# Attention steps placed between the products of the first eight gate and up units

**Profiler page.** The page is one execution under the profiler, slowest core; times in us unless marked ns, Lnnn a source line. Parts: engine busy times, 40 slices in busy tenths (PEclk is TensorE's granted clock), DMA queues, the critical chain, the costliest instruction groups (busy, mean ns, idle before and its releaser), DMA issues.

```text
span 2652.6 us, 36952 instructions; the slowest of 8 cores (2644.7 to 2652.6 us)
## 1 busy us (share of the span) xinstructions
PE 2530.6 (95%) x12579; PEld 1175.2 (44%) x12579; DVE 1735.9 (65%) x2188; ACT 984.3 (37%) x1296; POOL 81.4 (3%) x146
## 2 busy tenths in 40 slices
PE   2999997999999999999989999799999999999998
PEld 1444444444444444444444444444444444444444
DVE  5776447567775577777675554655777656777766
ACT  4233344243444443342222233623434444443321
POOL 0000000000001000000000000000000010000000
PEclk9999998999999999999999999999999999999999
DMA  7334202422226522237742221043222464222465
GB/s 176 127 144 158 80 17 89 182 96 83 93 92 147 143 94 82 82 109 248 249 154 96 80 80 64 17 159 143 85 91 80 131 145 122 80 82 94 169 220 198
DMA packets 72052, 317.08 MB, mean 120 GB/s; under 512 B 5241, under 2 KB 38064, under 8 KB 40128
## 3 DMA queue, kind: packets, MB, share of 16 engines
q0 software_dynamic: 19776, 155.33, 18.2%
q1 hardware_dynamic: 51456, 155.20, 17.4%
q10 hardware_dynamic: 640, 4.19, 0.6%
HBM read 190.97 MB, written 54.53 MB: 93 GB/s over the span
## 4 chain that ended last, share of the span: by engine, by line
PE 86%; DVE 5%; ACT 4%; issue 3%; DMA 1%; DVEq 0%; ACTq 0%; SPq 0%
PE pq L525 44%; PE pb L525 38%; ACT raw L1019 3%; DMA xbuf<-x 1%; DVE snap L788 1%; PE pb L613 1%; PE pb L692 1%; DVE o_n L998 1%; PE pb L611 1%; PE pb L626 0%; PE pq L682 0%; PE pb L704 0%; DVE bn L885 0%; DVE wdf L741 0%; ACT xn_b L1161 0%
## 5 line engine op out<-in xcount | busy, mean ns | idle before, releaser
L525 PE MATMUL pq<-X,wdf 128*128 128x512 bf16 x3264 | 731.0, 379 | 0.0
L525 PEld LDWEIGHTS pq<-X,wdf 128*128 128x128 bf16 x3264 | 316.1, 98 | 384.7 <-issue 9.1
L525 PE MATMUL pb<-X,wdf 128*128 128x512 bf16 x2176 | 483.9, 379 | 0.5 <-ACT snap L1059 0.5
L739 DVE TENSOR_TENSOR wdf<-raw 128x3072 bf16<-128x3072 bf16 (+2 forms) x184 | 341.6, 1857 | 3.0 <-DMA raw<-wd 1.4
L525 PEld LDWEIGHTS pb<-X,wdf 128*128 128x128 bf16 x2176 | 210.8, 98 | 257.4 <-issue 7.0
L1019 ACT ACTIVATE raw<-raw,zp_t 128x2048 bf16<-128x2048 bf16 (+2 forms) x120 | 259.5, 2163 | 0.0
L525 PE MATMUL pq<-X,raw 128*128 128x512 bf16 x1088 | 249.0, 382 | 8.6 <-DVE X L923 8.4
L525 PE MATMUL pb<-X,raw 128*128 128x512 bf16 x1088 | 245.8, 379 | 7.7 <-ACT raw L1019 7.7
L756 DVE TENSOR_TENSOR snap<-snap,snap 128x512 f32<-128x512 f32 x184 | 127.5, 693 | 170.9 <-ACT snap L1069 165.7
L741 DVE TENSOR_TENSOR wdf<-raw 128x2048 bf16<-128x2048 bf16 (+2 forms) x184 | 237.1, 1289 | 0.0
L525 PE MATMUL pq<-act,wdf 128*128 128x512 bf16 x1056 | 234.1, 379 | 0.0
(11 more groups left out here) (162 smaller groups left out, 2306.2 us busy)
## 6 DMA issues: line engine op xcount, KB each, us to landing
raw<-wg POOLq DMA_DIRECT2D x44, 1024.0 KB, 5.0
raw<-wu POOLq DMA_DIRECT2D x44, 1024.0 KB, 5.0
raw<-wd POOLq DMA_DIRECT2D x16, 1536.0 KB, 8.6
raw<-wd POOLq DMA_DIRECT2D x16, 1280.0 KB, 8.8
raw<-wq SPq DMA_DIRECT2D x16, 1024.0 KB, 5.6
raw<-wk SPq DMA_DIRECT2D x16, 1024.0 KB, 5.1
raw<-wv SPq DMA_DIRECT2D x16, 1024.0 KB, 5.0
raw<-wo SPq DMA_DIRECT2D x16, 1024.0 KB, 5.0
```

What stands on the lines that cost most here:

```text
L525: ins = e.matmul(bank[un.u % 2], weights(un, k, j), operand(un, name, j), start=(first and j == 0), stop=(j == un.nj - 1), skip_group_chec ...
L739: e.tensor_tensor(view(df, 0, [[n, 3], [1, n]]), view(raw, 0, [[n, 3], [1, n]]), view(raw, 3 * n, [[0, 3], [1, n]]), ALU.subtract).then_in ...
```

**Timings so far.**

| | before |
|---|---|
| time, median of 3 runs | 2655.82 us (2654.29 to 2656.28) |
| the profiled execution: its time, its span on the slowest core | 2654.36 us, 2652.6 us |
| TensorE (PE) busy | 2530.6 us, 95% |
| VectorE (DVE) busy | 1735.9 us, 65% |
| ScalarE (ACT) busy | 984.3 us, 37% |
| GpSimd (POOL) busy | 81.4 us, 3% |
| granted TensorE clock, mean of core 6 | 0.991 |

**Reference program.**

```python
xn = _layernorm(x)                                  # no scale, no bias
q, k, v = (xn @ Wq.T), (xn @ Wk.T), (xn @ Wv.T)     # (B, S, 16, 128), RoPE on q and k
scores = einsum('bshd,bstd->bsht', q, k) / sqrt(128)
attn = einsum('bsht,bstd->bshd', softmax(scores), v)
gate = silu(xn @ ((wq_gate - 128) * s_gate).T)      # 5632 wide
up = xn @ ((wq_up - 128) * s_up).T
y = x + attn @ Wo.T + (gate * up) @ ((wq_down - 128) * s_down).T
```

**Modification.**

- The order of units: 24 for Q, K and V, then the first four pairs of gate and up, then Wo, then the other pairs as before.
- The 32 batches of attention no longer have a stage. Steps of them stand at five places in each of the first seven gate and up units, 34 steps in use; all eight of these units use one set of banks, as the other holds the attention.
- The sums of attention's output, which Wo needs, go from VectorE to GpSimd: five sums of 128 x 1024 for each quarter of the batches, in its queue between the loads of the 8-bit weights.
- ScalarE and VectorE have their parts of a step (two copies; a reciprocal and a multiplication) at five places of the same units.
- The rows of the first chunk have eight places instead of four; all loads are issued before the first weights.
- SBUF is laid out anew, so that some loads and differences wait for other things than before (below: at the end of the fa units, and at the last load of rows for the second chunk).

```diff
+AHEAD = 4
         for g in range(NG):
             for j in range(GP[g]):
+                if g == 0 and j == AHEAD:
+                    for op in range(8):
+                        un = unit("wo", c, 8)
+                        un.op = op
                 for kind in ("gate", "up"):
...
-    xbuf = [at("xbuf", [128, 2048], F32, (56 + 8 * k) * KB) for k in range(4)]
+    xbuf = [at("xbuf", [128, 2048], F32, o * KB) for o in (56, 64, 72, 80, 120, 128, 136, 144)]
...
+    def banks(un):
+        return 1 if GU0 <= un.u - un.c * PER < WO0 else un.u % 2
+    def slots(un):
+        r = un.u - un.c * PER - GU0
+        return [5 * r + n for n in range(5)] if 0 <= r < 7 else []
...
 # SyncE, start of the first chunk
                 for k in range(8):
-                    issue_x(e, c, k, 0)
-                    if k == 3:
-                        load_raw(UNITS[base])
-                        load_raw(UNITS[base + 1])
+                    issue_x(e, k, 0)
+                load_raw(UNITS[base])
+                load_raw(UNITS[base + 1])
...
-                if c + 1 < NCH and k == 5:
-                    e.wait_ge(p_prod, 7 * (base + FZ0 + 7))
+                if c + 1 < NCH and k == 6:
                     load_rows(7)
...
 # GpSimd: loads of 8-bit weights
+            if k in (FA0, FA0 + 1):
+                e.wait_ge(p_prod, 7 * (un.c * PER + EF0))
+                e.wait_ge(v_df, 2 * (u - 2) + 2)
+            elif k in (FA0 + 8, FA0 + 9, FZ0 + 1):
+                e.wait_ge(p_prod, 7 * (u - 2) + 7)
...
+        def attn_sums(c, q):
...
+            e.wait_ge(a_at, NBAT * c + 8 * (q + 1))
+            e.tensor_tensor(view(asum, ASUM[S1] + 2048 * q, [[128, 8], [1, 128]]), x1a, x1b, ALU.add).then_inc(g_at, 1)
...
 # TensorE, in a unit: after products 2, 3, 4, 5 and 6
+            if steps:
+                attention(un.c, steps[0])
...
+        def attention(c, b):
+            t = NBAT * c + b
...
+            if b < NBAT:
+                if b >= 1:
+                    e.wait_ge(a_vt, t)
+                for j in range(4):
+                    g = BLOCKS[b] * 4 + j
+                    ins = e.transpose(pVT[:, j * 128:(j + 1) * 128], Vb[:, g * 128:(g + 1) * 128], eye_b[:])
+                ins.then_inc(p_vt, 1)
+            if 1 <= b <= NBAT:
+                e.wait_ge(a_vt, t)
+                if b >= 2:
+                    e.wait_ge(v_on, t - 1)
+                v = (b - 1) % 2 * 528
+                for j in range(4):
+                    g = BLOCKS[b - 1] * 4 + j
+                    ins = e.matmul(pq[:, j * 256:j * 256 + 129], Qb[:, g * 128:(g + 1) * 128],
+                                   VTS[:, v + j * 132:v + j * 132 + 129], start=True, stop=True)
+                ins.then_inc(p_av, 1)
+            if 2 <= b <= NBAT + 1:
+                e.wait_ge(v_on, t - 1)
+                if b >= 3:
+                    e.wait_ge(a_at, t - 2)
+                for j in range(4):
+                    ins = e.transpose(pOT[:, j * 128:(j + 1) * 128], ON[b % 2][:, j * 128:(j + 1) * 128], eye_b[:])
+                ins.then_inc(p_ot, 1)
...
 # VectorE
+            if k in (FA0 + 8, FA0 + 9):
+                e.wait_ge(s_acc[0], 16 * 4 * (un.c + 1))
+            if k == FZ0 + 1:
+                e.wait_ge(v_as, 3 * 22 * (un.c + 1))
...
+            late = k in (FA0 + 7, FA0 + 8, FZ0)
+            if k != PER - 1 and not late:
                 diffs(UNITS[u + 1])
             e.wait_ge(a_sn, 3 * u + 2)
             e.tensor_tensor(s4[:], s3[:], s4[:], ALU.add).then_inc(v_c, 1)
+            if steps:
+                normalize(un.c, steps[0] - 1)
...
+        def normalize(c, b):
...
+            e.wait_ge(p_av, t + 1)
+            e.reciprocal(r.rearrange("p (g o) -> p g o", o=1), av[:, :, 128:129]).then_inc(v_ri, 1)
...
+            e.tensor_tensor(ON[b % 2][:].rearrange("p (g d) -> p g d", d=128), av[:, :, 0:128],
+                            view(ri4, b % 3 * 4, [[1, 4], [0, 128]]), ALU.mult).then_inc(v_on, 1)
...
 # ScalarE
+        def evict_step(c, b):
+            t = NBAT * c + b
+            if b < NBAT:
+                e.wait_ge(p_vt, t + 1)
...
+                e.activation(view(VTS, b % 2 * 528, [[132, 4], [1, 128]]),
+                             pVT[:, 0:512].rearrange("p (g d) -> p g d", d=128), AF.Copy).then_inc(a_vt, 1)
...
+                if un.g == 0 and un.j == AHEAD:
+                    e.wait_ge(s_do[0], 16 * 4 * (un.c + 1))
+                if un.g == 1 and un.j == 0:
+                    e.wait_ge(s_acc[1], 16 * 4 * (un.c + 1))
                 e.wait_ge(v_c, 6 * u + 3)
                 e.activation(G[:, 0:512], BB[s], AF.Silu, scale=sgT[:, h0:h0 + 1]).then_inc(a_g, 1)
```

More of the change, by code:

```diff
@@ L125, in build_program @@
     Kb = at("Kb", [128, 16384], BF16, 120 * KB)
-    xbuf = [at("xbuf", [128, 2048], F32, (56 + 8 * k) * KB) for k in range(4)]
+    xbuf = [at("xbuf", [128, 2048], F32, o * KB) for o in (56, 64, 72, 80, 120, 128, 136, 144)]
     xn_b = [at("xn_b", [128, 2048], BF16, (88 + 4 * k) * KB) for k in range(4)]
[L128 to L132, removed]
+    TX = at("TX", [128, 8192], BF16, 104 * KB)
@@ L134, in build_program @@
+    xpre = at("xpre", [128, 2048], F32, 188 * KB)
+    xpre_n = at("xpre_n", [128, 2048], BF16, 188 * KB)
+    xn_l = [at("xn_l", [128, 2048], BF16, o * KB) for o in (24, 28, 32, 36, 140, 144, 148, 16)]
     attn = [at("attn", [128, 8192], BF16, (120 + 16 * k) * KB) for k in range(2)]
-    asum = {S1: at("asum", [128, 4096], BF16, 152 * KB), SA: at("asum", [128, 4096], BF16, 160 * KB),
-            DAB: at("asum", [128, 4096], BF16, 168 * KB)}
-    act7 = at("act7", [128, 7 * 12 * 512], BF16, 116 * KB)
@@ L139, in build_program @@
-    VTS = at("vT_s", [128, 3 * 528], BF16, 194 * KB)
-    ON = [at("o_n", [128, 512], BF16, 198 * KB + 1024 * k) for k in range(3)]
+    asum = at("asum", [128, 16384], BF16, 88 * KB)
+    ASUM = {S1: 0, SA: 1024, DAB: 8192}
+    act7 = at("act7", [128, 96 * 512], BF16, 56 * KB)
+    VTS = at("vT_s", [128, 2 * 528], BF16, 192 * KB)
+    ON = [at("o_n", [128, 512], BF16, 192 * KB + 2112 + 1024 * k) for k in range(2)]
     RAW = {
-        "qkv": [at("raw", [128, 4096], BF16, o * KB) for o in (152, 160)],
-        "ef": [at("raw", [128, 6144], BF16, o * KB) for o in (56, 68)],
+        "all": [at("raw", [128, 4096], BF16, o * KB) for o in (152, 170)],
+        "fa": [at("raw", [128, 5120], BF16, o * KB) for o in (130, 140)],
+        "fz": [at("raw", [128, 6144], BF16, o * KB) for o in (140, 167)],
@@ L157, in build_program @@
[L157 to L161, removed]
+        "all": [at("wdf", [128, 5120], BF16, o * KB) for o in (160, 178)],
+        "fa": [at("wdf", [128, 6400], BF16, o * KB) for o in (152, 170)],
+        "fz": [at("wdf", [128, 7680], BF16, o * KB) for o in (152, 179)],
+    }
+    SNAP = [at("snap", [128, 512], F32, 196 * KB + 256 + 2048 * k) for k in range(3)]
@@ L162, in build_program @@
+    STW = [(at("stw", [128, 2048], F32, 188 * KB), 0, 1024, 512),
+           (at("stw", [128, 4096], F32, 104 * KB), 512, 2048, 1024)]
+    STA = [(at("sta", [128, 8192], F32, 165 * KB), 0, 4608, 512),
+           (at("sta", [128, 2048], F32, 188 * KB), 0, 1024, 512)]
+    G = at("gate", [128, 2048], BF16, 188 * KB)
+    ST = [at("st", [128, 2048], F32, o * KB) for o in (0, 8)]
     OT = [at("outT", [128, 2048], BF16, o * KB) for o in (16, 20)]
     XR = [at("xres", [128, 2048], F32, o * KB) for o in (40, 48)]
-    scl_stage = at("scl_stage", [44, 384], F32, 120 * KB)
@@ L165, in build_program @@
-    m = 202 * KB
+    scl_stage = at("scl_stage", [44, 384], F32, 197 * KB)
+    m = 202 * KB + 256
     def ata(name, shape, dt, nbytes):
@@ L216, in build_program @@
     s_msk = sem("s_msk")
-    s_x = [sem(f"s_x{k}") for k in range(4)]
+    s_x = [sem(f"s_x{k}") for k in range(8)]
     s_raw = [sem(f"s_raw{k}") for k in range(2)]
@@ L271, in build_program @@
     PER = len(UNITS) // NCH
-    QKV0, WO0 = 0, 24
-    EF0 = 32
+    GU0 = 24
+    WO0 = GU0 + 2 * AHEAD
+    EF0 = WO0 + 8
+    FA0 = EF0 + 2 * (GP[0] - AHEAD)
     FZ0 = PER - 8
+    EIGHT = list(range(GU0, WO0)) + list(range(EF0, PER))
     TILES = (0, 4, 1, 5, 2, 6, 3, 7)
@@ L280, in stage, with raw_of, before, part @@
     def stage(un):
-        return "qkv" if un.kind == "qkv" else "ef"
+        return un.kind if un.kind in ("fa", "fz") else "all"
+    def raw_of(un):
+        return RAW[stage(un)][un.u % 2]
     def df_of(un):
-        if un.kind == "wo" and un.op == 0:
-            return DF["first"][0]
         return DF[stage(un)][un.u % 2]
+    def banks(un):
+        return 1 if GU0 <= un.u - un.c * PER < WO0 else un.u % 2
+    def before(un):
+        for v in range(un.u - 1, -1, -1):
+            if banks(UNITS[v]) == banks(un):
+                return UNITS[v]
+        return None
+    def slots(un):
+        r = un.u - un.c * PER - GU0
+        return [5 * r + n for n in range(5)] if 0 <= r < 7 else []
+    def part(place, n):
+        t, first, far, near = place
```

(168 more changed lines are left out.)

205 lines of the change are left out of this document (75 added, 130 removed).

**Estimate beforehand.** It took TensorE to be short of work, not of speed, where the change acts. Sum: 2656 - 54 - 2 (clock's dip) - 12 + 18 + 10 + 4, about 2620 us; range 2592 to 2650.

**After the run.** Run time stayed within half a per cent, down by 0.24%.

| | before | after |
|---|---|---|
| time, median | 2654.7 us | 2648.61 us |
| span of the profiled execution, slowest core | 2652.6 us | 2646.5 us |
| TensorE busy | 2530.6 us | 2526.3 us |
| VectorE busy | 1735.9 us | 1748.5 us |
| GpSimd busy | 81.4 us | 178.3 us |

The ratio after to before is 0.9976, 95% interval 0.9965 to 0.9987: faster by 0.24%, 6 us, where 36 us were forecast. (The median of before is of ten runs, the three of the first table among them.) Medians are of all runs; the ratios leave out the runs in which the cores of a die were held at a lower clock and took longer.

A forecast was written before the change was run, and what follows sets the result against it.

The forecast's parts named there:

- the price of the stalls: Gate and up units: VectorE's order, ScalarE and GpSimd work make TensorE wait, 16 to 20 us in all.
- way to the other side: All sixteen units on four banks stall about 4 us each, 64 us instead of 18, ending at 2666 us; slower: 0.10.
- TensorE's part: Attention steps between products of seven units: 0.8 us each, 27 us a chunk; two stages give back about 54 us.
- the other stalls: Gate and up units: 1.7 us a pair, up to 10 us a chunk with the ScalarE and GpSimd work.
- the start: First chunk's rows: eight places let all be asked for at once, before the weights; 12 us saved.
- the new waits for stores: End of the first down products: VectorE and ScalarE wait for accumulating stores, perhaps 5 us a chunk.
- other moved loads and sums: Loads and sums moved elsewhere by the change: 4 us lost.

**Why the prediction was wrong.**

It forecast 2620 us and a change of 36 us; the kernel took 2648.61 us, 6 us less than before. The direction was right, the size was not.

- **Main cause: GpSimd's sums, moved off VectorE, blocked VectorE.** The 40 sums take 2.1 to 3.7 us each on GpSimd. While one runs, a VectorE instruction with two SBUF operands does not: sums of 0.69 us took 2.4, differences of 1.75 us took 3.66. VectorE comes late to the normalizations, TensorE waits up to 9.9 us and then runs a stretch at the lower clock. With the sums left out the kernel took 2616.5 us, with GpSimd writing zeros in their place 2617.91 us, with the sums back on VectorE 2626.23 us. So the blocking costs 32 us of time: 16.7 us in the seven units with steps of the first chunk (135.36 us against 118.64) and 15.6 us in the second.
- **The step that failed: the price of the stalls.** The prediction put all stalls of VectorE's order, ScalarE and GpSimd together at 16 to 20 us. Measured are 27 us a chunk, 54 in all: seven units took 135.36 us, where seven units without steps at 12.25 us and 34 steps at 0.67 us make 108.5. It had the place right, VectorE's sums and differences of weights ahead of the next normalization. But it took the two engines' work as independent; their shared access to SBUF was missing from the sum, and it had the slower sums of GpSimd only as its way to the other side. By coming late themselves the sums cost TensorE only one wait, of 0.3 us. Add 32 us to 2620 and the result is 2652.
- **Right: TensorE's part.** A step of attention, twelve small matmuls, was put at 0.8 us and took 0.67 us (0.22 + 0.23 + 0.22). Without GpSimd's sums the seven units take 118.64 us in the first chunk, 10 us over the 108.5, and in the second 12 us: the other stalls are about what was forecast, "up to 10" a chunk. (VectorE's work in a pair of units, put near 28 us, was 26 us there.)
- **Right: the start, a little short.** 12 us were forecast for giving the first chunk's rows eight places instead of four, and the first product came 16.4 us earlier. VectorE's idle time of 11.5 us was not all: the differences of the first weights, which took 3 us ahead of the sixth block's statistics, moved behind the eighth's.
- **Right in mechanism, low in size: the new waits for stores.** 5 us a chunk were forecast at the end of the first down units; 6.7 and 6.9 us were lost. With one of the eight accumulating stores of each chunk left out the kernel took 2644.79 us, and the wait for the store behind it grew. From there to the next chunk's first product, and to the end, the changed kernel lost another 4.6 us of its lead, where 4 us stood for other moved loads and sums; no run shows which of these made it.
- **The way to the other side**, all sixteen units stalled by 4 us, 64 us, to 2666 us, came near in its sum (54 us) and not in its course: the stalls came to about 12, 7 and 4 us in the three gate units behind up units of the first chunk, and the up units ran nearly free.

**What to carry to other kernels.**

Before work goes from VectorE to GpSimd, look at the operands on both sides: if GpSimd reads SBUF while VectorE's instructions read two operands there, the two take turns, as they did here, and a VectorE instruction can be late by the whole of GpSimd's slower one. Idle time of GpSimd in a profile is then no free room; here the sums were cheaper on VectorE, at 0.68 us each, behind the instructions that TensorE waits for (2626.23 us against 2648.61). When a stage is folded into the products, the tightest chain through an engine that works in order sets the gain, so price what that engine does ahead of the awaited instruction and not only its busy share.

**What the runs showed of the hardware.**

- VectorE and GpSimd seem to exclude each other by whole instructions, not by a share: a sum of 0.42 us of VectorE took 2.33 us and ended 0.28 us after GpSimd's, and GpSimd's own sums grew from 2.12 to as much as 3.7 us. It held for bf16 and for fp32 (0.69 us became 2.61).
- What counts is where the operands are: VectorE's instructions with one operand in PSUM kept 0.69 us beside GpSimd's sums, and those with two in SBUF kept 0.69 us beside GpSimd's fills (0.94 us for 128 x 1024).
- A store of 1 MB that accumulates in DRAM landed a median of 9.1 us after its issue in the changed kernel (8.5 before). Two waits for such stores stood in a row here: with the first taken away, 4 of the 13.6 us lost at this place in both chunks came back.
